# Decoder layer with 16 experts on one core: four staging buffers refilled by SyncE, first bias copied ahead, second biases in a table

## Chip, core and metric

The kernel runs on one core of a Trainium2 chip. The metric is the device time of one execution in microseconds (us); lower is better. The core's engines are named as the profile names them: PE (TensorE, matrix products), DVE (VectorE), ACT (ScalarE), POOL (GpSimd) and SP (SyncE, which only issues DMAs and waits). "fp32r" is the form of fp32 in which PE multiplies fast, with a shorter mantissa; the kernel splits every fp32 operand into a high and a low fp32r part and adds three products.

## What is computed

One pre-norm decoder layer on x of shape 32 x 128 x 256 (32 sequences of 128 tokens, width 256):

```python
x = x + attention(layernorm(x))                # 16 heads
x = x + gated_cross(layernorm(x), ctx, ctx)    # 8 heads, decay gates, group norm
x = x + experts(layernorm(x))                  # 16 experts, top 4 for each token

def experts(h):
    probs = softmax(h @ router_w + router_b)
    topw, topi = top_k(probs, 4)               # weights divided by their sum
    for e in range(16):                        # c[:, e] is 0 unless e was picked
        hmid = gelu(h @ w1[e] + b1[e])         # 256 -> 512
        out += (hmid @ w2[e] + b2[e]) * c[:, e]    # 512 -> 256
```

## The kernel before, in words

The program has three stages. **Attention** goes through 16 pairs of sequences and **cross** through 32 sequences; both are software pipelines in which every engine has its own loop and waits on semaphores. The cross stage also routes: POOL scatters each token's normalised row, with its weights and number (288 columns), to the regions of its four experts in an internal tensor `routed_rows`. The **expert stage** then works through tiles of 256 routed rows. Expert e has a number of tiles known only at run time (`t_first` holds the first tile of each); engines read four such bounds at a time (`tile_bounds`), then run four experts written out, first tile apart, further tiles in a loop. Expert u of the four uses weight set u.

One tile i runs so:
- SP (`load_rows`, L515) loads the tile's rows into `xt_rows` (L520), once PE has transposed the tile before, and its last 32 columns into `xt_meta` (L523), once DVE has copied those of the tile before. Ahead of each expert it writes a block of padding rows behind the next expert's region (L512). SP runs about two tiles ahead of PE.
- PE (`tile`, L1449) makes the hidden layer in four chunks m (`ups`), the transposes of the next tile's rows between them (`turn`, L1418), and the second product of the tile before (`downs`) in two blocks k of 128 rows. `downs` begins each block with a matmul of `ones_r` and `b2_r` (L1440), which adds the second bias: row 0 of `b2_r` is the bias's high part, row 32 its low part, the other rows are zero.
- ACT (`tile`, L1175) does the Gelu of each chunk with bias `e_b1` (L1166), copies the transposed rows to `e_xh` (L1159) and the hidden layer to `e_hh` (L1173).
- DVE (`tile`, L953) subtracts to get the low parts `e_xl` (L936) and `e_hl` (L942), and scales and evicts the result as `e_y` (L950), after waiting until the scatter of the tile before has ended (`added`).
- POOL adds `e_y` into the output rows by an indirect DMA (L613).

**Weights.** A set is w1 and w2 of one expert, 1.05 MB in two DMAs (`load_w`, L443 and L445). It arrives in one of two staging buffers of `w_in`, and is split: ACT copies it to `w_hi` in four quarters (L1046), DVE subtracts to get `w_lo` (L765). There are four split sets. Experts 0 and 1 are loaded by SP near the start of the program and split in the first eight rounds of the cross stage, expert 2 before the expert stage; the split of expert e+2 is part of the first tile of expert e. A buffer is free for the next load when DVE has ended its split (semaphore `w_lo_s`). In the kernel before, ACT issues that load: `refill(e + 1)` (L1048, called at L1191) at the start of expert e waits for the split of e+1 and loads e+3.

**Biases.** At the start of each expert ACT drains, copies four columns of `b1_sb` to `e_b1` (L1193) and drains. The second bias of an expert (256 numbers on one partition) comes with its weights (L447) and is split by DVE into `b2_r` in the first and second quarter of the weight split (L761, L764).

**Between attention and cross** every engine waits for `setup`, which DVE signals after a few small operations (L771 to L779); then the first context tiles `c_t` (L493) and `c_x` (L496) are loaded by SP.

In the trace, "b_r" is `b2_r`, "e_b" is `e_b1`, and `w_parts` are `w_hi` and `w_lo`.

Of the kernel before, what the change touches and what calls it, by code (L numbers as in the profile page):

```python
# [23 lines left out]
F32 = mybir.dt.float32  # L24
F32R = mybir.dt.float32r
# [7 lines left out]
P = 128  # L33
# [108 lines left out]
def decoder_layer(nc, x, ctx_t, w_qk_t, w_v_t, w_o_t, gate_w_t, gate_b, gn_w, gn_b,  # L142
                  router_w, router_b, w1, b1, w2, b2, consts, row_ids, out):
    stack = ExitStack()
    with stack:
# [157 lines left out]
        cleared = step("cleared", 8)  # L303
# [51 lines left out]
        w_in = sb("w_in", [P, 2, WN])  # L355
# [39 lines left out]
        e_b1 = sb("e_b1", [P, HC])  # L395
# [14 lines left out]
        ld_w = [step(f"ld_w{u}", 48) for u in range(2)]  # L410
# [30 lines left out]
        def load_w(engine, e, u):  # L441
# [5 lines left out]
            engine.dma_start(b2_in[:, u], b2[bass.ds(e, 1)]).then_inc(ld_w[u].sem, 16)  # L447
# [7 lines left out]
        def _(sp):  # L455
# [26 lines left out]

            load_w(sp, 0, 0)
            load_w(sp, 1, 1)
            sp.wait_ge(setup.sem, setup.at(0))

# [38 lines left out]
            def expert(e, first, end, tail_follows):  # L525
# [8 lines left out]
                load(first)  # L534
                with sp.If(end > first + 1):
                    with sp.Fori(first + 1, end) as i:
                        load(i)

            def four_experts(four, last):
# [4 lines left out]
                for u in range(4):  # L544
                    expert(4 * four + u, at[u], at[u + 1], tail_follows=not (last and u == 3))
# [12 lines left out]
        def _(pool):  # L558
# [4 lines left out]
            def attention(i, u, on, half_):  # L563
# [74 lines left out]
        def _(dve):  # L638
# [117 lines left out]
            def split_w(e, u, quarter):  # L756
# [8 lines left out]
                dve.tensor_tensor(w_lo[u][:, at], w_in[:, u % 2, at], w_hi[u][:, at].bitcast(F32), ALU.subtract  # L765
# [4 lines left out]
            dve.wait_ge(cleared.sem, cleared.at(0))  # L770
            dve.tensor_scalar(minus_bias[:], gate_bias[0:X_HEADS], -1.0, None, ALU.mult)  # L771
# [227 lines left out]
        def _(act):  # L999
# [38 lines left out]
            skewed(act, PAIRS, 4, attention)  # L1038

            def split_w(e, u, half_of_e, quarters=range(4)):  # L1040


                act.wait_ge(ld_w[u % 2].sem, ld_w[u % 2].at(half_of_e))
                for quarter in quarters:
                    at = slice(quarter * WN // 4, (quarter + 1) * WN // 4)
                    act.copy(w_hi[u][:, at], w_in[:, u % 2, at]).then_inc(w_hi_s.sem, 1)  # L1046

            def refill(e, u):  # L1048

                act.wait_ge(w_lo_s.sem, w_lo_s.at(e))  # L1050
                load_w(act, e + 2, u % 2)
# [3 lines left out]
            def cross(i, w, on, half_, quarter_):  # L1055
# [93 lines left out]
                if isinstance(i, int) and i == 6:  # L1149
                    refill(0, 0)  # L1150
# [10 lines left out]
            def hidden(i, m):  # L1161
# [4 lines left out]
                act.activation(e_h[:, m], ps_hid[m], ACT.Gelu, bias=e_b1[:, m:m + 1]).then_inc(hidden_s[m].sem, 1)  # L1166
# [8 lines left out]
            def tile(i, split=None):  # L1175

                hidden(i, 0)
                hidden(i, 1)
                hidden(i, 2)
# [3 lines left out]
                hidden(i, 3)  # L1183
# [5 lines left out]
            def expert(e, u, half_, first, end, splits, loads):  # L1189
# [327 lines left out]
```

## Time and profile before

| | |
|---|---|
| median of three runs | 991.93 us (991.79 to 992.97) |
| the profiled execution | 993.94 us, its span 992.2 us |
| mean granted clock of TensorE | 0.958 |
| PE busy | 909.6 us (92%) |
| DVE busy | 650.2 us (66%) |
| ACT busy | 598.6 us (60%) |
| POOL busy | 435.5 us (44%) |
| DMA | 100.35 MB, 101 GB/s on average |

The rows come from one profiled execution, with times from the start of its span, which is 1.7 us shorter than the execution's own time. Attention runs to about 145 us, the cross stage to 468, the expert stage to the end. "Idle before" in a row is the time that an engine stood still before an instruction, and what ended it; "issue" means that the profile shows no releaser, which for an engine's own queue of DMA issues and drains is the common case.

### The profile page before, as it was taken

To read this page: it belongs to the slowest core of one execution; us is meant where nothing else is said; L and a number is where in the kernel's file an instruction comes from. 1 tells how busy PE (TensorE), PEld (TensorE's weight loads), DVE (VectorE), ACT (ScalarE), POOL (GpSimd) and SP (SyncE) were. 2 spreads that over 40 slices of the span, in tenths; PEclk is the share of its full clock that TensorE was granted. 3 is DMA by queue.
4 is the path that set the end of the run, shared out by engine and by line. 5 is a ranking of instruction groups with operands and counts; after the bars stand their busy time and mean duration, and the time that the engine had idled before them with its cause. 6 is when DMAs were issued, how large, how long until landed. Compare 5 with 4: busy or idle time off the path is not lost.

```text
span 992.2 us, 26389 instructions
## 1 busy us (share of the span) xinstructions
PE 909.6 (92%) x7049; PEld 854.8 (86%) x7050; DVE 650.2 (66%) x2054; ACT 598.6 (60%) x1724; POOL 435.5 (44%) x593
## 2 busy tenths in 40 slices
PE   9999969999999999982869799979999999799995
PEld 6999958888888889871768799979999989799995
DVE  6777746888888888874255565556565565375553
ACT  4555536777767777762545566557665666475662
POOL 3111100255455455456134355544555555355555
PEclk9999988999999999985788999999999999999998
DMA  6400001243333333324466645665564765645554
GB/s 200 133 0 0 1 24 47 68 146 109 104 112 107 101 109 113 107 88 156 135 150 135 166 75 89 114 116 120 90 142 78 151 129 90 144 73 93 87 88 56
DMA packets 114737, 100.35 MB, mean 101 GB/s; under 512 B 31152, under 2 KB 106048, under 8 KB 114688
## 3 DMA queue, kind: packets, MB, share of 16 engines
q0 software_dynamic: 26976, 38.03, 21.4%
q1 hardware_dynamic: 76484, 47.07, 17.5%
q10 hardware_dynamic: 11228, 14.70, 4.5%
q8 instruction: 19, 0.31, 0.1%
q14 instruction: 30, 0.25, 0.1%
HBM read 52.82 MB, written 46.92 MB: 101 GB/s over the span
## 4 chain that ended last, share of the span: by engine, by line
PE 64%; DVE 9%; DMA 9%; issue 6%; ACT 3%; DVEq 3%; POOL 2%; SPq 1%; ACTq 1%; POOLq 0%
PE psum L1231 36%; DMA out_rows<-e_y,e_idx 8%; PE psum L1376 5%; PE psum L1372 3%; PE psum L1352 3%; PE psum L1418 2%; PE psum L1329 2%; PE psum L1325 2%; DVE w_parts L765 1%; PE psum L1296 1%; PE psum L1358 1%; DVE e_y L950 1%; PE psum L1340 1%; PE psum L1327 1%; PE psum L1241 1%
## 5 line engine op out<-in xcount | busy, mean ns | idle before, releaser
L1231 PE MATMUL psum<-e_xh,w_parts 128*128 (+1 forms) x1152 | 248.8, 289 | 28.1 <-DVE e_xl L936 20.1
L613 POOL DMA_INDIRECT out_rows<-e_y,e_idx x144 | 237.2, 1647 | 59.4 <-issue 56.5
L1231 PEld LDWEIGHTS psum<-e_xh,w_parts 128*128 128x128 f32 x1152 | 197.7, 195 | 31.8 <-issue 31.8
L1231 PE MATMUL psum<-w_parts,e_hh 128*128 128x256 f32 x1152 | 218.9, 285 | 1.3 <-DVE e_hl L942 1.3
L1166 ACT ACTIVATE e_h<-psum,e_b 128x256 f32<-128x256 f32 x288 | 133.1, 475 | 132.5 <-PE psum L1231 116.2
L1231 PEld LDWEIGHTS psum<-w_parts,e_hh 128*128 128x128 f32 x1152 | 177.0, 190 | 2.2 <-DVE e_hl L942 2.1
L1231 PE MATMUL psum<-e_xl,w_parts 128*128 (+1 forms) x576 | 165.1, 287 | 0.0
L1231 PE MATMUL psum<-w_parts,e_hl 128*128 128x256 f32 x576 | 161.0, 279 | 0.0
L600 POOL DMA_INDIRECT routed_rows<-pay,r_dst x128 | 125.4, 980 | 45.5 <-issue 44.6
L936 DVE TENSOR_TENSOR e_xl<-psum,e_xh 128x512 f32 (+1 forms) x73 | 50.4, 691 | 139.8 <-ACT e_xh L1159 139.8
L612 POOL TENSOR_TENSOR tick<-half 1x1 f32 (+1 forms) x144 | 43.3, 300 | 198.9 <-DVE e_y L950 178.7
L942 DVE TENSOR_TENSOR e_hl<-e_h,e_hh 128x256 fp32r<-128x256 f32 x288 | 109.6, 421 | 13.1 <-ACT e_hh L1173 13.0
L1376 PE MATMUL psum<-x_qt,c_x 128*128 128x128 f32 x512 | 115.1, 317 | 0.0
L1231 PEld LDWEIGHTS psum<-e_xl,w_parts 128*128 128x128 f32 x576 | 112.3, 195 | 0.0
L1231 PEld LDWEIGHTS psum<-w_parts,e_hl 128*128 128x128 f32 x576 | 109.0, 189 | 0.0
L1173 ACT CAST e_hh<-e_h 128x256 fp32r<-128x256 f32 x288 | 104.2, 408 | 3.5 <-issue 0.2
L1372 PE MATMUL psum<-v_c,x_c 128*128 128x33 f32 x512 | 82.0, 244 | 0.4 <-DVE x_c L849 0.2
L1372 PEld LDWEIGHTS psum<-v_c,x_c 128*128 128x128 f32 x512 | 77.6, 192 | 1.2 <-DVE x_c L849 0.3
L1376 PEld LDWEIGHTS psum<-x_qt,c_x 128*128 128x128 f32 x512 | 78.4, 195 | 0.0
L950 DVE TENSOR_SCALAR e_y<-psum,e_wt 128x256 f32<-128x256 f32 x144 | 69.1, 480 | 0.8 <-issue 0.4
L1418 PE MATMUL psum<-cst,xt_rows 128*128 128x128 f32 x292 | 44.8, 277 | 15.6 <-DMA xt_rows<-routed_rows 15.6
L1159 ACT CAST e_xh<-psum 128x512 f32 (+1 forms) x73 | 42.9, 587 | 24.9 <-PE psum L1418 20.7
(198 smaller groups left out, 1823.0 us busy)
## 6 DMA issues: line engine op xcount, KB each, us to landing
xt_rows<-routed_rows SPq DMA_DIRECT2D x73, 256.0 KB
w_in<-w ACTq DMA_DIRECT2D x28, 512.0 KB
routed_rows<-pad SPq DMA_DIRECT2D x16, 288.0 KB, 2.9
res<-x SPq DMA_DIRECT2D x16, 256.0 KB, 2.8
c_t<-ctx_t SPq DMA_DIRECT2D x32, 128.0 KB
c_x<-ctx_t SPq DMA_DIRECT2D x128, 32.0 KB
out_rows<-res SPq DMA_DIRECT2D x32, 128.0 KB
xt_meta<-routed_rows SPq DMA_DIRECT2D x73, 32.0 KB
```

The costliest lines, as they stand in the source:

```text
L600: pool.indirect_dma_start(routed, bass.IndirectOffsetOnAxis(ap=r_dst[:, slot, k:k + 1], axis=0), pay[:, slot, :], None).then_inc(scatter[s ...
L612: pool.tensor_tensor(tick[0:1, bass.ds(BLOCKS * i + k, 1)], half[0:1, 0:1], half[0:1, 0:1], ALU.add)
L613: pool.indirect_dma_start(out, bass.IndirectOffsetOnAxis(ap=e_idx[k][:], axis=0), e_y[k][:], None, compute_op=ALU.add).then_inc(added[k].s ...
L936: dve.tensor_tensor(e_xl[:, now].rearrange("p a c r -> p (a c) r"), ps_x, e_xh[:, now].rearrange("p a c r -> p (a c) r").bitcast(F32), ALU ...
L942: dve.tensor_tensor(e_hl[:, m], e_h[:, m], e_hh[:, m].bitcast(F32), ALU.subtract).then_inc(h_lo[m].sem, 1)
L950: dve.tensor_scalar(e_y[k][:], ps_y[k], e_wt[:, bass.ds(i % 2, 1), k, bass.ds(e, 1)].rearrange("p a b -> p (a b)"), None, ALU.mult).then_i ...
L1166: act.activation(e_h[:, m], ps_hid[m], ACT.Gelu, bias=e_b1[:, m:m + 1]).then_inc(hidden_s[m].sem, 1)
L1173: act.copy(e_hh[:, m], e_h[:, m]).then_inc(gelu[m].sem, 1)
L1231: mm = pe.matmul(out_, a, b, start=(first and n == 0), stop=(last and n == len(todo) - 1))
L1372: mm = pe.matmul(ps_h[u][:, h], x_c[:, h], v_c[:, u, h], start=True, stop=True)
L1376: mm = pe.matmul(ps_s[:, h], c_x[:, v, h // 4, h % 4], x_qt[:, v, h // 4], start=True, stop=True)
L1418: mm = pe.transpose(ps_x[:, c, k * P:(k + 1) * P], xt_rows[:, k, c * P:(c + 1) * P], ident)
```

## The change

Four edits, all on how weights and biases reach the experts:

1. `w_in` has four buffers, one for each weight set of a group of four. SP loads experts 0 and 1 near the start, 2 and 3 after `setup`, and expert e+4 in the course of expert e, behind the loads for its first tile, once the split of e has ended. ACT issues no weight loads.
2. The second biases of all experts are loaded at once, 4096 numbers on one partition, into the memory of staging buffers 2 and 3. ACT copies them to row 0 of a table `b2_r` after attention, DVE subtracts into row 32 in two halves before it signals `setup`. The two small DVE operations for each expert go.
3. `ones_r` and `b2_r` have 33 rows in place of 128; PE takes the expert's 256 columns of the table by a register, and adds the bias behind the first three products.
4. `e_b1` has four places; ACT copies the bias of expert e+1 at the start of expert e, without drains.

On SP, at the start of the cross stage, there stood before

```order
L481 DMA gw<-gate_w_t 128x6x16
L443 DMA w_in<-w1 128x2x512
L445 DMA w_in<-w2 128x4x256
L447 DMA b2_in<-b2 1x256
L443 DMA w_in<-w1 128x2x512
L445 DMA w_in<-w2 128x4x256
L447 DMA b2_in<-b2 1x256
L493 DMA c_t<-ctx_t 128x2x128 [waits setup]
L496 DMA c_x<-ctx_t 32x2x128 x4
```

and now

```order
L483 DMA gw<-gate_w_t 128x6x16
L485 DMA w_in<-b2 1x4096
L446 DMA w_in<-w1 128x2x512
L448 DMA w_in<-w2 128x4x256
L446 DMA w_in<-w1 128x2x512
L448 DMA w_in<-w2 128x4x256
L446 DMA w_in<-w1 128x2x512 [waits setup]
L448 DMA w_in<-w2 128x4x256
L446 DMA w_in<-w1 128x2x512
L448 DMA w_in<-w2 128x4x256
L498 DMA c_t<-ctx_t 128x2x128
L501 DMA c_x<-ctx_t 32x2x128 x4
```

Two weight sets stand between the wait for `setup` and the first context tile. On ACT, at the start of an expert, there stood before

```order
L443 DMA w_in<-w1 128x2x512 [waits w_lo_s]
L445 DMA w_in<-w2 128x4x256
L447 DMA b2_in<-b2 1x256
L1193 COPY e_b1<-b1_sb 128x4
L1166 ACTIVATE e_h<-psum,e_b1 128x256 [waits h_lo0,up0]
```

and now

```order
L1192 COPY e_b1<-b1_sb 128x4 [waits b1_s]
L1164 REGISTER_ALU
L1167 ACTIVATE e_h<-psum,e_b1 128x256 [waits h_lo0,up0]
L1167 ACTIVATE e_h<-psum,e_b1 128x256 [waits h_lo1,up1]
L1167 ACTIVATE e_h<-psum,e_b1 128x256 [waits h_lo2,up2]
```

The wait for `w_lo_s` has left ACT. It stands on SP now, behind the rows of the expert's first tile and in front of those of the next:

```order
L525 ISA [waits rows_t,tail]
L525 DMA xt_rows<-routed_rows 128x2x256
L528 ISA [waits rows_meta]
L528 DMA xt_meta<-routed_rows 128x2x32
L446 DMA w_in<-w1 128x2x512 [waits w_lo_s]
L448 DMA w_in<-w2 128x4x256
L543 REGISTER_ALU
L543 COMPARE_AND_BRANCH
L544 UNCONDITIONAL_BRANCH
L525 ISA [waits rows_t,tail]
L525 DMA xt_rows<-routed_rows 128x2x256
```

The diff, cut to its core:

```diff
-        b2_in = sb("b2_in", [1, 2, DIM])
-        b2_r = [sb(f"b2_r{k}", [P, DIM], F32R) for k in range(4)]
-        ones_r = sb("ones_r", [P, P], F32R)
+        b2_r = sb("b2_r", [33, EXPERTS, DIM], F32R)
+        ones_r = sb("ones_r", [33, P], F32R)
-        w_in = sb("w_in", [P, 2, WN])
+        w_in = sb("w_in", [P, 4, WN])
+        b2_in = w_in[0:1, 2:4, :].rearrange("p a (e d) -> p (a e) d", d=DIM)
-        e_b1 = sb("e_b1", [P, HC])
+        e_b1 = sb("e_b1", [P, 4, HC])
...
 (SP, near the start)
-            load_w(sp, 0, 0)
-            load_w(sp, 1, 1)
+            sp.dma_start(b2_in, b2.rearrange("(a e) d -> a e d", a=1)).then_inc(ld_b2.sem, 16)
+            for e in range(2):
+                load_w(sp, e, e)
             sp.wait_ge(setup.sem, setup.at(0))
+            for e in (2, 3):
+                load_w(sp, e, e)
...
 (SP, expert)
                 load(first)
+                if refills:
+                    sp.wait_ge(w_lo_s.sem, w_lo_s.at(e))
+                    load_w(sp, e + 4, u)
...
 (POOL, in attention)
-                    for k in range(4):
-                        pool.memset(b2_r[k][:].bitcast(F32), 0.0).then_inc(cleared.sem, 1)
+                    pool.memset(b2_r[:].bitcast(F32), 0.0).then_inc(cleared.sem, 1)
...
 (DVE, split_w)
-                if quarter == 0:
-                    dve.tensor_copy(b2_r[u][0:1, :], b2_in[:, u % 2])
-                if quarter == 1:
-                    dve.wait_ge(w_lo_s.sem, w_lo_s.at(e, 1))
-                    dve.tensor_tensor(b2_r[u][32:33, :], b2_in[:, u % 2], b2_r[u][0:1, :].bitcast(F32), ALU.subtract)
...
 (DVE, before setup)
+            dve.wait_ge(b2_hi.sem, b2_hi.at(0))
+            for half_ in range(2):
+                at = slice(half_ * EXPERTS // 2, (half_ + 1) * EXPERTS // 2)
+                dve.tensor_tensor(b2_r[32:33, at], b2_in[:, at], b2_r[0:1, at].bitcast(F32), ALU.subtract)
...
 (ACT, after attention)
+            act.wait_ge(ld_b2.sem, ld_b2.at(0))
+            act.copy(b2_r[0:1], b2_in).then_inc(b2_hi.sem, 1)
...
 (ACT, expert)
-                if loads:
-                    refill(e + 1, (u + 3) % 4)
-                act.drain()
-                act.copy(e_b1[:], b1_sb[:, bass.ds(e, 1)].rearrange("p a m -> p (a m)"))
-                act.drain()
+                act.wait_ge(b1_s.sem, b1_s.at(e))
+                if follows:
+                    act.copy(e_b1[:, (u + 1) % 4], b1_sb[:, bass.ds(e + 1, 1)].rearrange("p a m -> p (a m)")
+                             ).then_inc(b1_s.sem, 1)
...
 (PE, downs)
-                        pe.matmul(ps_y[k], ones_r[:], b2_r[u][:], start=True, stop=False)
...
+                    if m == 0:
+                        pe.matmul(ps_y[k], ones_r[:], b2_r[:, bass.ds(e, 1)].rearrange("p a d -> p (a d)"),
+                                  start=False, stop=False)
```

## Rows read from the trace of the kernel before

**Rows 1.** Windows, expert stage: stretch, us, busy (xcount) by engine, clock, DMA share, GB/s.

```profile
476.00:992.00 516.00, 472.19 (x3888) 466.17 (x3888) 288.78 (x870) 306.93 (x717) 261.12 (x288) 0.97 0.58 111
```

**Rows 2.** List of waits, 466 to 992: us in total, times, longest us.

```profile
ACT e_b L1193 <- issue: 50.4, 13, 8.0
...
PE psum L1231 <- DVE e_xl L936: 20.1, 10, 5.4
PE psum L1418 <- DMA xt_rows<-routed_rows: 15.6, 3, 11.4
```

**Rows 3.** Chain of waits, 500 to 520: start, length (us), what.

```profile
501.96 1.91 DVE w_parts L765 x3
...
505.52 0.19 ACT e_b L1193
```

**Rows 4.** Timeline of PE: start, length (us), what, idle before, releaser.

```profile
489.44 0.28 PE L1231 MATMUL psum<-e_xh,w_parts 128*128 x1
...
492.36 0.60 PE L1418 MATMUL psum<-cst,xt_rows 128*128 128x128 f32 x4
...
508.69 0.57 PE L1231 MATMUL psum<-e_xh,w_parts 128*128 x1 [5.17 <-DVE e_xl L936]
...
513.36 0.60 PE L1418 MATMUL psum<-cst,xt_rows 128*128 128x128 f32 x4
...
519.30 0.58 PE L1231 MATMUL psum<-e_xh,w_parts 128*128 x1 [2.40 <-DVE e_xl L936]
...
570.25 0.58 PE L1231 MATMUL psum<-e_xh,w_parts 128*128 x1 [5.36 <-DVE e_xl L936]
...
651.16 0.60 PE L1418 MATMUL psum<-cst,xt_rows 128*128 128x128 f32 x4
...
655.75 0.38 PE L1231 MATMUL psum<-e_xh,w_parts 128*128 x1 [1.05 <-DVE e_xl L936]
```

**Rows 5.** Single program lines: ns least/median/most, first and last start (us).

```profile
L761 DVE CAST b_r<-b_in x16: 273/277/367, 148.0 to 877.5; 1x256 fp32r<-1x256 f32 x16
...
L764 DVE TENSOR_TENSOR b_r<-b_in,b_r x16: 415/415/440, 155.0 to 878.5; 1x256 fp32r<-1x256 f32 x16
...
L1036 ACT CAST a_z2hi<-psum x16: 585/585/585, 21.5 to 139.1; 128x512 fp32r<-128x512 f32 x16
...
L572 POOL MEMSET c_x<- x1: 1807/1807/1807, 14.6 to 14.6; 128x2048 f32 x1
```

**Rows 6.** DMA from 640 to 650: GB/s in 40 slices; scatter queue: packets, MB.

```profile
GB/s 49 57 57 168 225 246 262 320 156 4 66 0 49 156 90 295 393 344 295 311 275 201 168 221 275 301 275 258 306 260 186 194 212 229 246 266 250 209 160 4
...
q0 software_dynamic: 425, 0.39, 29.4%
```

**Rows 7.** Timeline of ACT, DVE, SP and PE between attention and cross.

```profile
139.10 0.58 ACT L1036 CAST a_z2hi<-psum 128x512 fp32r<-128x512 f32 x1 [3.10 <-PE psum L1296]
...
143.43 0.69 DVE L709 TENSOR_TENSOR res<-res,psum 128x512 f32<-128x512 f32 x1 [3.02 <-PE psum L1231]
...
145.03 0.37 SPq L493 DMA_DIRECT2D c_t<-ctx_t  x1
...
148.68 1.07 PE L1352 MATMUL psum<-x_qt,gw_t 128*40 128x128 f32 x4 [0.46 <-ACT x_qt L1073]
```

**Rows 8.** DMA from 144 to 152: GB/s in 40 slices of 0.2 us.

```profile
GB/s 0 0 0 0 0 0 0 0 0 0 51 90 317 305 318 292 228 315 243 156 164 82 123 156 277 200 95 110 67 82 85 49 128 3 0 0 0 0 0 0
```

**Rows 9.** Timeline of SP: issues of one tile's rows and meta columns.

```profile
645.32 0.37 SPq L520 DMA_DIRECT2D xt_rows<-routed_rows  x1
651.23 0.37 SPq L523 DMA_DIRECT2D xt_meta<-routed_rows  x1
```

**Rows 10.** DMA issues of the whole program: KB each, us to landing.

```profile
cst<-consts SPq DMA_DIRECT2D x1, 64.0 KB, 4.5
```

**Rows 11.** DMA from 30 to 40: GB/s in 40 slices of 0.25 us.

```profile
GB/s 176 180 107 47 85 79 69 8 58 77 95 187 149 179 138 295 385 385 385 361 348 365 369 336 381 176 258 320 369 385 373 385 385 373 381 385 275 258 74 20
```

**Rows 12.** Chain of waits, 150 to 200, cross stage.

```profile
188.58 0.44 DVE b_r L764
```

More of the change, by code:

```diff
@@ L408, in decoder_layer @@
         ps_x = banks[HC + BLOCKS].rearrange("p (c r) -> p c r", c=CH)
-        ld_w = [step(f"ld_w{u}", 48) for u in range(2)]
+        ld_w = [step(f"ld_w{u}", 32) for u in range(4)]
+        ld_b2 = step("ld_b2", 16)
+        b2_hi = step("b2_hi")
+        b1_s = step("b1_s")
         w_hi_s = step("w_hi_s", 4)
@@ L523, in load_rows, with expert @@
                 sp.dma_start(xt_meta[:], from_[:, :, DIM:PAY]).then_inc(ld_meta.sem, 16)
-            def expert(e, first, end, tail_follows):
+            def expert(e, u, first, end, tail_follows, refills):
                 if tail_follows:
@@ L544, in four_experts @@
                 for u in range(4):
-                    expert(4 * four + u, at[u], at[u + 1], tail_follows=not (last and u == 3))
+                    expert(4 * four + u, u, at[u], at[u + 1], tail_follows=not (last and u == 3), refills=not last)
             write_tail(0)
@@ L1038, in _, with split_w @@
             skewed(act, PAIRS, 4, attention)
-            def split_w(e, u, half_of_e, quarters=range(4)):
-                act.wait_ge(ld_w[u % 2].sem, ld_w[u % 2].at(half_of_e))
+            act.wait_ge(ld_b2.sem, ld_b2.at(0))
+            act.copy(b2_r[0:1], b2_in).then_inc(b2_hi.sem, 1)
+            def split_w(e, u, four_of_e, quarters=range(4)):
+                act.wait_ge(ld_w[u].sem, ld_w[u].at(four_of_e))
                 for quarter in quarters:
                     at = slice(quarter * WN // 4, (quarter + 1) * WN // 4)
[L1046 to L1051, printed above, removed]
+                    act.copy(w_hi[u][:, at], w_in[:, u, at]).then_inc(w_hi_s.sem, 1)
             act.wait_ge(setup.sem, setup.at(0))
@@ L1165, in hidden @@
                     act.wait_ge(h_lo[m].sem, h_lo[m].at(i - 1))
-                act.activation(e_h[:, m], ps_hid[m], ACT.Gelu, bias=e_b1[:, m:m + 1]).then_inc(hidden_s[m].sem, 1)
+                act.activation(e_h[:, m], ps_hid[m], ACT.Gelu, bias=e_b1[:, u, m:m + 1]).then_inc(hidden_s[m].sem, 1)
             def high_half(i, m):
@@ L1173, in high_half, with tile @@
                 act.copy(e_hh[:, m], e_h[:, m]).then_inc(gelu[m].sem, 1)
[L1175 to L1179, printed above, removed]
+            def tile(i, u, split=None):
+                for m in range(3):
+                    hidden(i, u, m)
                 rows(i + 1)
@@ L1182, in tile @@
                     split_w(*split, [0])
-                hidden(i, 3)
+                hidden(i, u, 3)
                 for m in range(HC):
@@ L1187, in tile, with expert @@
                     split_w(*split, [1, 2, 3])
-            def expert(e, u, half_, first, end, splits, loads):
-                if loads:
-                    refill(e + 1, (u + 3) % 4)
-                act.drain()
-                act.copy(e_b1[:], b1_sb[:, bass.ds(e, 1)].rearrange("p a m -> p (a m)"))
-                act.drain()
-                tile(first, (e + 2, (u + 2) % 4, half_ + 1) if splits else None)
+            def expert(e, u, four_, first, end, splits, follows):
+                act.wait_ge(b1_s.sem, b1_s.at(e))
+                if follows:
+                    act.copy(e_b1[:, (u + 1) % 4], b1_sb[:, bass.ds(e + 1, 1)].rearrange("p a m -> p (a m)")
+                             ).then_inc(b1_s.sem, 1)
+                tile(first, u, (e + 2, (u + 2) % 4, four_ + (u + 2) // 4) if splits else None)
                 with act.If(end > first + 1):
                     with act.Fori(first + 1, end) as i:
-                        tile(i)
-            refill(1, 1)
+                        tile(i, u)
             act.wait_ge(ld_b1.sem, ld_b1.at(0))
+            act.copy(e_b1[:, 0], b1_sb[:, 0]).then_inc(b1_s.sem, 1)
             act.wait_ge(store.sem, store.at(SEQS - 1))
-            split_w(2, 2, 1)
+            split_w(2, 2, 0)
             act.wait_ge(tiling.sem, tiling.at(0))
@@ L1210, in four_experts @@
                     begun = not (isinstance(four, int) and four == 0 and u == 0)
-                    expert(4 * four + u, u, 2 * four + u // 2, at[u], at[u + 1],
-                           splits=begun and (not last or u < 2), loads=begun and (not last or u == 0))
+                    expert(4 * four + u, u, four, at[u], at[u + 1],
+                           splits=begun and (not last or u < 2), follows=not (last and u == 3))
             four_experts(0, False)
@@ L1459, in tile @@
                 if has(i - 1):
[L1460 removed]
+                    downs(i - 1, e_before, u_before, 0, (2, 3))
                 ups(i, u, 3)
                 if has(i - 1):
[L1463 removed]
+                    downs(i - 1, e_before, u_before, 1, range(HC))
             def expert(e, u, first, end):
[L1466 removed]
+                tile(first, e, u, e - 1, (u + 3) % 4)
                 with pe.If(end > first + 1):
                     with pe.Fori(first + 1, end) as i:
[L1469 removed]
+                        tile(i, e, u, e, u)
             pe.wait_ge(tiling.sem, tiling.at(0))
```

23 lines of the change are left out of this document (8 added, 15 removed).

## The prediction

> **What bounds the kernel now.** I read the busy shares by stage first [rows 1]: in the expert stage proper, 476 to 992 us, PE is busy 472.2 of 516 us. A saving must end PE's idle time there, 44 us, or its slow matmuls. The list of waits [rows 2] names the causes: PE waits 20.1 us for DVE's `e_xl` (L936) and 15.6 us for rows from memory (11.4 of them once, before the first tile), and ACT sits idle 50.4 us before the copy of the first bias (L1193), 13 times, up to 8.0 us.
>
> The chain of waits around one gap [rows 3] shows how those belong together. DVE ends the split of a weight set at 503.86 (501.96 + 1.90). Only then may ACT issue the refill of that buffer: three DMAs and a drain later it copies the bias (505.52), then come three Gelus and the copy of the rows, DVE makes their low half, and PE, which was done at 503.52 (508.69 - 5.17), starts the next tile at 508.69. So ACT stands behind `w_lo_s`, a wait that only the refill needs. It hurts after an expert with one tile, where the split ends late. PE's timeline [rows 4] has three such gaps: 5.17, 2.40 and 5.36 us. After such a gap the matmuls run at the lower clock: from the start of a tile to its transposes (L1418) is 2.92 us at full clock (489.44 to 492.36) but 4.67 us after the first gap (508.69 to 513.36). I take those 1.75 us for the others too.
>
> **Experts with one tile: ACT no longer waits.** The refill moves to SP, the bias is already there. What is late next is DVE, which makes `e_xl` only after its split. The split gets shorter by its two operations on the second bias, 0.28 and 0.42 us [rows 5], together 0.7.
> - First pair of gaps (508.69, 519.30). DVE's split ends at 503.2, `e_xl` takes 0.7, PE starts at about 504.05: 0.5 us of gap in place of 5.17. But a new wait appears: SP's refill for expert 7 needs `w_lo_s` of expert 3, and that is this same split. Queued on SP behind that wait are the rows of the next tile. Weights and rows now go together, 1.05 + 0.29 MB. Speeds: in the window from 640 us [rows 6] one weight set, 0.39 MB of scatter and one set of rows (0.26 + 0.03 MB) moved between 643.5 and 649.8, 1.7 MB at 270 GB/s. A DMA issued at 145.03 [rows 7] had its bytes flowing 1.4 us later [rows 8]. So: 503.2 + 1.4 + 1.34/0.27 = 509.6, while PE wants the rows at 504.05 + 2.92 = 507.0: a stall of 2.6 us at L1418. The rest of a tile is 3.5 us (from 513.36 to 516.90, that is 519.30 - 2.40), so the next tile starts at 513.1, not at 519.30: 6.2 us, and it runs at full clock, 1.75 us. I take 0.25 off for a slower clock after the new stall: **7.7 us gained** (4 if DVE is held by its scatters, 9 without the stall).
> - Third gap (570.25). With the same 0.5 us left of 5.36 it gives 4.9 us, and 1.75 for the clock. Tiles that follow more closely wait more for the scatters, 0.5 off: **6.1 us gained** (4 to 7).
> - Four gaps of about 1.1 us, the first at 655.75 [rows 4], the others at 744, 797 and 811, end with `e_xl` straight behind a split. Each shrinks by 0.7: **2.8 us gained** (1 to 4).
> - Where every engine reads the next four tile bounds, the gaps stay. ACT's refill and bias copy before long experts go too, but PE has no gap there; nothing counted. The bias matmul moves behind the first three products and gets its address from a register, as the products around it have; nothing counted.
>
> **Weights in front of rows.** At an expert's start SP issues its first rows, waits for DVE before the meta columns, issues the refill, then the next rows. In long experts the meta issue comes late (651.23 for rows issued at 645.32 [rows 9]), so the weights leave right before the next rows instead of well before them on another queue. The window from 640 us again: weights issued from 644.4, bytes from 645.8, 1.7 MB at 270 GB/s to 652.1; PE's transposes of those rows began at 651.16 [rows 4]. That is 0.9 us of stall. Of the eight experts 4 to 11, the two first ones behind a reading of bounds have their meta columns early and pay nothing; six pay 0.9: **5.4 us lost** (0 to 14). One queue works in order, as the first loads show: 64 KB issued behind 512 KB took 4.5 us to land [rows 10], though at 300 GB/s they alone need 0.2 us.
> The Trainium skill speaks against this term: its page DMA: Bandwidth & Descriptors, section Issuing engines are not separate DMA queues, says that the DMAs of all issuing engines share the same 16 DMA engines and that another issuer only saves the sequencer's time. By it, moving the refill from ACT to SP loses nothing here; that is the second rival.
>
> **The start of the cross stage.** The table of second biases is made between the two stages. ACT's copy of 1x4096 takes at most 8 x 0.585 = 4.7 us by its copies of 512 elements [rows 5] and less, since one instruction pays the fixed part once. Its last attention copy ends at 139.68 [rows 7], so it is done by 144.4 at the latest; DVE's last addition ends at 144.12, so this is hidden. DVE's two subtractions of 1x2048: 0.415 us for 256 elements [rows 5] and 0.69 for 512 [rows 7] make 2.3 us each, 4.5 together. Nothing hides them: `setup` is signalled after them, and PE, ACT, SP and DVE's own statistics wait for it. **4.5 us lost** (4 to 5). POOL's memset of 33x4096 (3.6 us by 1.81 for 2048 columns [rows 5]) stands in attention, where POOL has two small operations for each pair of sequences and waits for the rest; nothing counted (3.6 us if it were late for one pair).
> Then SP: staging buffers 2 and 3 hold the raw biases until `setup`, so 2.1 MB are issued after it and before the first `c_t`, which was issued at 145.03 and used from 148.68 on [rows 7]. With `setup` at 149.5 and bytes from 150.9, 2.23 MB at the 355 GB/s that the same weights reached between 34 and 39 us [rows 11] end at 157.2, and `c_t` has landed at 157.4. PE wants it at 148.68 + 4.5 = 153.2. **4.2 us lost** (0 if the queue doesn't hold it, 6 if POOL's write of the padding rows takes its share). The later steps hang on the gates made from `c_t`, so the shift stays.
> DVE's small bias operations in the first eight rounds go, and they stand in the chain there [rows 12]: two pairs of 0.7 us, less the first 0.3, **1.1 us gained**.
>
> **Sum.** Experts: 7.7 + 6.1 + 2.8 - 5.4 = 11.2 gained. Cross stage: 4.5 + 4.2 - 1.1 = 7.6 lost. Net 3.6 us off the profiled execution's 993.94, so 990.3. The median of the three runs, 991.93, is 2.0 below that execution, which gives **988.3**.
>
> **Rivals.**
> - *Slower: weights hold up the rows.* If a weight set beside scatters takes 5.5 us and not 3.9, each of the six starts stalls 2.5 us, and expert 3 another 1.6: 9.6 + 1.6 = 11.2 us more, 999.5 as a median. It turns the sign from a stall of 0.9 + 3.6/6 = 1.5 us for each start. For it: DMA is busy 58% of the expert stage [rows 1]. Against: rows had 5.8 us from issue to use.
> - *The queue costs nothing.* Rows and weights share engines either way: 5.4 + 2.6 us less in the experts gives 980.3; if `c_t` isn't held either, 976.1. The 64 KB load [rows 10] speaks against it.
> - *DVE takes ACT's place.* It makes the next `e_xl` only behind its split, and its split behind two waits for scatters. If these hold the tiles after short experts, the 13.8 us of the three gaps become 9: 4.8 more, 993.1 as a median, no change.
>
> **Chances.** The forecast, 984.5 to 992, 44%; the free queue, in part or whole, 18%; DVE in ACT's place 16%; weights ahead of rows 22%. A measurement here tells about 0.2%, 2 us, from no change, and the forecast's own band reaches across that: faster by more 52%, within 22%, slower 26%. The range, 978 to 999.5, leaves out the free queue in whole (7%) and the worst of the stalls (11%).
>
> **What would show it.** Right: PE's idle time before the first cross transposes grows by 4.5 us and a wait of about 4 us for `c_t` follows; in the experts no PE gap above 1 us stands behind `e_xl`, L1193's idle time is near nothing, and PE's waits for `xt_rows` rise from 3 to about ten, 0.5 to 2.6 us each. Wrong: those waits above 15 us besides the first, or none new; `setup` late by other than 4.5 us; DVE waiting for scatters before the tiles after short experts.

## The result, and the profile after

The changed kernel takes **1035.54 us** (median of four runs, 1033.38 to 1036.2) where the kernel before takes 992.45 (four runs, 991.79 to 994.47): a ratio of 1.0424, interval 1.0405 to 1.0442. The forecast was 988.3 with a range of 978.0 to 999.5; the measured time is 36 us above its upper end.

The profiled execution has a span of 1033.6 us, 41.4 more than before. Its first expert tile starts 11.96 us later (488.41 for 476.45), and from there to the end takes 545.2 us where it took 515.75: 29.4 us more. The window of the expert stage, columns as in [rows 1]:

```profile
488.41:1033.60 545.19, 522.18 (x3888) 481.60 (x3888) 283.56 (x844) 310.10 (x716) 267.57 (x288) 0.98 0.55 103
```

PE is *busy* 50.0 us longer than in [rows 1], with the same 3888 matmuls and a clock no lower (0.98 for 0.97). Its idle time fell from 43.8 to 23.0 us. So the lost time does not show as a wait; it lies inside matmuls. The list of waits after the change, 466 us to the end, answers to [rows 2]:

```profile
DVE e_idx L955 <- DMA out_rows<-e_y,e_idx: 27.6, 27, 2.6
...
PE psum L1417 <- DMA xt_rows<-routed_rows: 17.3, 5, 11.8
...
ACT e_b L1192 <- issue: 11.5, 4, 3.4
...
PE psum L1230 <- DVE e_xl L942: 2.7, 2, 1.9
```

What the change aimed at did happen: ACT's idle time before the first bias fell from 50.4 us in 13 places to 11.5 in 4 (the readings of tile bounds), and PE's waits for `e_xl` from 20.1 to 2.7 us. Where the time went shows in PE's timeline of one steady tile, from its transposes (L1417) to the next ones, columns as in [rows 4]:

```profile
630.07 0.60 PE L1417 MATMUL psum<-cst,xt_rows 128*128 128x128 f32 x4
...
632.17 0.28 PE L1230 MATMUL psum<-w_parts,e_hl 128*128 128x256 f32 x1
632.37 0.38 PE L1443 MATMUL psum<-b_r,ones_r 33*128 x1
632.68 0.50 PE L1230 MATMUL psum<-w_parts,e_hh 128*128 128x256 f32 x2
633.02 0.28 PE L1230 MATMUL psum<-w_parts,e_hl 128*128 128x256 f32 x1
...
637.19 0.60 PE L1417 MATMUL psum<-cst,xt_rows 128*128 128x128 f32 x4
```

A tile takes 7.12 us. In the kernel before it took 6.32, as these rows of its PE timeline show:

```profile
581.20 0.60 PE L1418 MATMUL psum<-cst,xt_rows 128*128 128x128 f32 x4
...
583.06 0.28 PE L1440 MATMUL psum<-b_r,ones_r 128*128 128x256 f32 x1
583.17 0.40 PE L1231 MATMUL psum<-w_parts,e_hh 128*128 128x256 f32 x2
...
587.52 0.60 PE L1418 MATMUL psum<-cst,xt_rows 128*128 128x128 f32 x4
```

Neither tile has an idle gap. In the old one a matmul starts about every 0.12 us, and behind the bias matmul (0.28 us long, most of it overlapping its neighbours) the next one starts after 0.11. In the new one 0.85 us pass from the `e_hl` product ahead of the bias matmul (632.17) to the one behind it (633.02); the same four matmuls with 128 rows take 0.47 (below, first experiment). That is 0.4 us for each bias matmul, two to a tile: the 0.80. The matmul has 33 rows instead of 128, and *less* data costs more. Over 72 tiles it makes 57 us, an estimate that takes every tile as this one.

The start of the cross stage, which answers to [rows 7], is 12.04 us late at PE's first gates (160.72 for 148.68):

```profile
140.88 3.60 ACT L1046 CAST b_r<-w_in 1x4096 fp32r<-1x4096 f32 x1
...
144.72 0.69 DVE L716 TENSOR_TENSOR res<-res,psum 128x512 f32<-128x512 f32 x1 [3.02 <-PE psum L1230]
145.44 4.48 DVE L776 TENSOR_TENSOR b_r<-w_in,b_r 1x2048 fp32r<-1x2048 f32 x2
...
150.94 0.37 SPq L446 DMA_DIRECT2D w_in<-w  x1
...
153.09 0.66 SPq L498 DMA_DIRECT2D c_t<-ctx_t  x1
...
160.72 1.05 PE L1351 MATMUL psum<-x_qt,gw_t 128*40 128x128 f32 x4 [6.59 <-DMA c_t<-ctx_t]
```

ACT's copy ends at 144.48, hidden as forecast. DVE's two subtractions take 4.48 us, the forecast's 4.5. The wait for `c_t` is 6.59 us, not 4.2. And DVE's last addition of attention is already 1.29 us late (144.72 for 143.43). That comes from one place, at the start of attention:

```profile
29.48 3.74 POOL L585 MEMSET b_r<- 33x4096 f32 x1
...
29.67 3.63 DVE L670 CAST tri_before<-cst 128x128 bf16<-128x128 f32 x1
...
29.81 3.50 DVE L683 TENSOR_TENSOR a_z2lo<-psum,a_z2hi 128x512 fp32r<-128x512 f32 x1
```

In the kernel before, the same cast took 0.42 us beside four short memsets:

```profile
29.92 1.37 POOL L578 MEMSET b_r<- 128x256 f32 x4
...
30.11 0.42 DVE L663 CAST tri_before<-cst 128x128 bf16<-128x128 f32 x1
```

### The profile page after: what moved, and what is told of

Its sections match the earlier page's. It is cut to its first block, busy times and chain, and to the rows that moved or that the text cites. A ratio compares the mean times of both kernels' runs of the same rounds, so it can differ in the third digit from the quotient of the medians.

```text
span 1033.6 us, 26341 instructions
## 1 busy us (share of the span) xinstructions
PE 959.2 (93%) x7049; PEld 869.5 (84%) x7050; DVE 649.6 (63%) x2024; ACT 605.2 (59%) x1725; POOL 445.9 (43%) x590
## 4 chain that ended last, share of the span: by engine, by line
PE 72%; DMA 8%; DVE 7%; issue 4%; DVEq 3%; POOL 3%; ACT 2%; SPq 1%; POOLq 0%; ACTq 0%
PE psum L1230 42%; PE psum L1375 5%; DMA out_rows<-e_y,e_idx 5%; PE psum L1443 3%; PE psum L1371 3%; PE psum L1417 3%; PE psum L1351 3%; PE psum L1328 2%; PE psum L1324 2%; PE psum L1357 1%; PE psum L1295 1%; DMA xt_rows<-routed_rows 1%; PE psum L1326 1%; POOL routed_rows L607 1%; PE psum L1339 1%
## 5 line engine op out<-in xcount | busy, mean ns | idle before, releaser
L620 POOL DMA_INDIRECT out_rows<-e_y,e_idx x144 | 233.8, 1623 | 49.9 <-issue 48.0
L1230 PE MATMUL psum<-e_xh,w_parts 128*128 (+1 forms) x1152 | 244.4, 285 | 9.2 <-issue 6.5
L1230 PE MATMUL psum<-w_parts,e_hh 128*128 128x256 f32 x1152 | 242.1, 300 | 0.8 <-DVE e_hl L948 0.6
L1167 ACT ACTIVATE e_h<-psum,e_b 128x256 f32<-128x256 f32 x288 | 135.2, 474 | 164.5 <-PE psum L1230 157.8
L1230 PEld LDWEIGHTS psum<-e_xh,w_parts 128*128 128x128 f32 x1152 | 194.9, 192 | 10.4 <-issue 10.3
L942 DVE TENSOR_TENSOR e_xl<-psum,e_xh 128x512 f32 (+1 forms) x73 | 50.4, 691 | 176.7 <-ACT e_xh L1160 176.7
L619 POOL TENSOR_TENSOR tick<-half 1x1 f32 (+1 forms) x144 | 49.9, 346 | 231.5 <-DVE e_y L956 199.2
L948 DVE TENSOR_TENSOR e_hl<-e_h,e_hh 128x256 fp32r<-128x256 f32 x288 | 115.2, 422 | 39.1 <-ACT e_hh L1174 37.7
L1174 ACT CAST e_hh<-e_h 128x256 fp32r<-128x256 f32 x288 | 109.0, 406 | 33.2 <-PE psum L1230 33.2
L1417 PE MATMUL psum<-cst,xt_rows 128*128 128x128 f32 x292 | 44.8, 277 | 17.3 <-DMA xt_rows<-routed_rows 17.3
```

The costliest lines, as they stand in the source:

```text
L619: pool.tensor_tensor(tick[0:1, bass.ds(BLOCKS * i + k, 1)], half[0:1, 0:1], half[0:1, 0:1], ALU.add)
L620: pool.indirect_dma_start(out, bass.IndirectOffsetOnAxis(ap=e_idx[k][:], axis=0), e_y[k][:], None, compute_op=ALU.add).then_inc(added[k].s ...
L942: dve.tensor_tensor(e_xl[:, now].rearrange("p a c r -> p (a c) r"), ps_x, e_xh[:, now].rearrange("p a c r -> p (a c) r").bitcast(F32), ALU ...
L948: dve.tensor_tensor(e_hl[:, m], e_h[:, m], e_hh[:, m].bitcast(F32), ALU.subtract).then_inc(h_lo[m].sem, 1)
L1174: act.copy(e_hh[:, m], e_h[:, m]).then_inc(gelu[m].sem, 1)
L1230: mm = pe.matmul(out_, a, b, start=(first and n == 0), stop=(last and n == len(todo) - 1))
```

## The experiments

Theory: the bias matmul with 33 rows costs 0.4 us each, and that is most of the loss; the rest is the start of the cross stage and weights issued ahead of rows on SP. Rivals: the matmul's new place behind the first products, or its address from a register, costs the time; or the weights do. Medians of before in the three batches are 994.26 (seven runs), 994.22 (19) and 993.86 (15); each ratio is against its own. The changed kernel itself was timed only beside the four runs of 992.45, so a difference in us from it is about 1.8 us too small; the ratios are free of that.

**Table and ones with 128 rows.** Everything else as changed; place and register address stay.

```diff
-        b2_r = sb("b2_r", [33, EXPERTS, DIM], F32R)
-        ones_r = sb("ones_r", [33, P], F32R)
+        b2_r = sb("b2_r", [128, EXPERTS, DIM], F32R)
+        ones_r = sb("ones_r", [128, P], F32R)
```

> The changed kernel with the bias table and the ones on 128 rows again (rows 1 to 31 and 33 to 127 zero), the rest as changed. Theory A, the shape: a matmul over 33 rows between matmuls over 128 rows costs PE 0.4 us each in this place, 0.80 us for a tile (a steady tile lasts 7.12 us in the changed kernel and 6.32 before). Then the tile is back at 6.32 us and the time falls by 72 x 0.80 = 57 us, to about 978, less what the longer tiles had hidden, so 978 to 990. Theory B, the place in the sum or the address from a register: the tile stays at 7.12 us and the time at 1035.

**1002.46 us** (four runs, 1000.35 to 1005.04), ratio 1.0075 (1.0046 to 1.0104): 33.1 us of the 43 come back by this alone (by the ratios 34.6). The bias matmul's own row, ns least, median and most:

```profile
L1443 PE MATMUL psum<-b_r,ones_r x144: 277/280/415, 495.5 to 991.7; 128*128 x130, 128*128 128x256 f32 x14
```

and its place in PE's timeline:

```profile
633.29 0.28 PE L1230 MATMUL psum<-w_parts,e_hl 128*128 128x256 f32 x1
633.40 0.28 PE L1443 MATMUL psum<-b_r,ones_r 128*128 x1
633.52 0.40 PE L1230 MATMUL psum<-w_parts,e_hh 128*128 128x256 f32 x2
633.76 0.28 PE L1230 MATMUL psum<-w_parts,e_hl 128*128 128x256 f32 x1
```

0.12 us between matmuls again, with the same place and the same register: both rivals fall. But the time lies 12 us above the 978 to 990 that the shape theory expected. Of 57 us of tile time only 33 came back. In this run's expert stage PE is busy 475.2 of 515.0 us, 47 less than after the change, and idle 39.8, 17 more, so the shorter tiles run into other waits. Two of them, the first DVE's and the second PE's:

```profile
DVE e_idx L955 <- DMA out_rows<-e_y,e_idx: 86.6, 73, 3.6
...
PE psum L1417 <- DMA xt_rows<-routed_rows: 29.0, 11, 11.9
```

**The kernel before with a bias matmul of 33 rows.** The tables stay as they were and only a slice is read, in the old place at the head of a block.

```diff
-                        pe.matmul(ps_y[k], ones_r[:], b2_r[u][:], start=True, stop=False)
+                        pe.matmul(ps_y[k], ones_r[0:33], b2_r[u][0:33], start=True, stop=False)
```

> The kernel before with one edit: the bias matmul reads 33 rows of its two operands in place of 128, at its old place ahead of the products and with its old fixed address. Theory A (shape): the steady tile goes from 6.32 to about 7.1 us and the time from 992 to 1030 to 1049. Theory B (place or register): 6.32 us and 992.

**1025.17 us** (two runs), ratio 1.0311 (1.0273 to 1.0349): 30.9 us from one slice, 5 us less than the 1030 at which the expectation began. A steady tile takes 7.05 us (587.08 to 594.13) and not 6.32.

```profile
L1440 PE MATMUL psum<-b_r,ones_r x144: 375/381/579, 482.9 to 1013.2; 33*128 33x256 f32 x144
```

The same loss from the other side, with neither the move nor the register: the shape is the cause.

**65 rows.**

```diff
-        b2_r = sb("b2_r", [33, EXPERTS, DIM], F32R)
-        ones_r = sb("ones_r", [33, P], F32R)
+        b2_r = sb("b2_r", [65, EXPERTS, DIM], F32R)
+        ones_r = sb("ones_r", [65, P], F32R)
```

> The changed kernel with the bias table and the ones on 65 rows. If only shapes of up to 64 rows cost PE the extra time, the tile lasts 6.32 us and the time is that of the version with 128 rows. If any shape under 128 rows does, it lasts 7.12 us and the time is 1035.

**1004.63 us** (two runs), ratio 1.0104 (1.0069 to 1.0139), within the spread of the 128-row run.

```profile
L1443 PE MATMUL psum<-b_r,ones_r x144: 281/283/415, 496.2 to 991.0; 65*128 x130, 65*128 65x256 f32 x14
```

So it isn't that the shape differs from its neighbours': 65 rows among 128 cost nothing, 33 rows cost 0.4 us. Where between 33 and 65 the cost begins was not measured. The Trainium skill, page TensorEngine Tiling (Array Packing), section Key Properties, says that a change of the tiling mode drains TensorE. Its rule fits the trace (33 rows: 0.85 us across four matmuls; 65 rows 0.48, 128 rows 0.47), but no run here shows the mode itself.

**Context tiles before the weights.** Weight sets 2 and 3 are issued behind the context tiles of the first two rounds.

```diff
-            for e in (2, 3):
-                load_w(sp, e, e)
...
+                if isinstance(i, int) and i == 1:
+                    load_w(sp, 2, 2)
+                    load_w(sp, 3, 3)
                 if on(4):
                     sp.wait_ge(h_out.sem, h_out.at(i - 4))
```

> The changed kernel with weight sets 2 and 3 issued behind the first two rounds' context tiles instead of ahead of them. If the queue works in order, PE's wait of 6.6 us for the first context tile goes and the cross stage starts 6 to 7 us earlier, 1029. If the two sets only share the engines with the context tiles, they still do for the second round and little changes: 1033 to 1035.

**1029.06 us** (two runs), ratio 1.035 (1.0314 to 1.0385), 6.5 us less than the changed kernel (7.3 by the ratios). The wait is gone; PE is now released by ACT:

```profile
151.25 0.37 SPq L496 DMA_DIRECT2D c_t<-ctx_t  x1
...
154.91 1.07 PE L1352 MATMUL psum<-x_qt,gw_t 128*40 128x128 f32 x4 [0.46 <-ACT x_qt L1077]
```

6.59 us of wait on the path are about 6.5 us of the run: the shift stays to the end, as the prediction had it, at 1.6 times its size.

**The refill back on ACT**, in the 128-row kernel: ACT issues the weights of e+4 at the start of expert e. It waits for a split that ended long ago, since there are four buffers.

```diff
 (SP, expert)
-                if refills:
-                    sp.wait_ge(w_lo_s.sem, w_lo_s.at(e))
-                    load_w(sp, e + 4, u)
...
 (ACT, expert)
+                if refills:
+                    act.wait_ge(w_lo_s.sem, w_lo_s.at(e))
+                    load_w(act, e + 4, u)
                 tile(first, u,
```

> The version with 128 bias rows (1002.5 us), with one edit more: ACT issues the refill of expert e+4 at the start of expert e, on its own queue, in place of SP; four buffers and everything else stay, and the split that the refill waits for has nearly always ended. Theory C, the order on SP's queue: rows no longer stand behind weights, PE's waits for rows beyond the first fall from 17 us back to about 4 (as before), and the clock gets some of its low stretches back: 986 to 991. Theory D, the engines are shared either way and the weights merely come at another time: the waits stay near 17 us and the time at 1000 to 1003.

**993.94 us** (ten runs, 992.33 to 996.88), ratio 0.9998 (0.9972 to 1.0024): 8.5 us less than with the refill on SP. That is what a cost of weights ahead of rows asks for. It lies between what the two theories expected (986 to 991, and 1000 to 1003), and fits two explanations: another queue, or another moment. Expert 3, which the prediction singled out, lets both be seen. With the refill on SP (128 rows), the timelines have

```profile
512.32 2.49 DVE L767 TENSOR_TENSOR w_parts<-w_in,w_parts 128x512 fp32r<-128x512 f32 x4
...
514.84 0.38 SPq L446 DMA_DIRECT2D w_in<-w  x1
...
516.33 0.38 SPq L525 DMA_DIRECT2D xt_rows<-routed_rows  x1
...
522.20 1.12 PE L1417 MATMUL psum<-cst,xt_rows 128*128 128x128 f32 x4 [3.19 <-DMA xt_rows<-routed_rows]
```

The split ends at 514.81, the refill leaves at 514.84, and behind it the rows: the stall that the prediction put at 2.6 us here is 3.19. With the refill on ACT the rows leave at 513.67 and PE doesn't wait:

```profile
513.67 0.37 SPq L525 DMA_DIRECT2D xt_rows<-routed_rows  x1
...
519.66 0.60 PE L1417 MATMUL psum<-cst,xt_rows 128*128 128x128 f32 x4
```

**The refill on SP, one expert later, in the same place.** Expert e loads the weights of e+3, so the split waited for (that of e-1) ended long before; the weights still stand right in front of the next rows.

```diff
-                if refills:
-                    sp.wait_ge(w_lo_s.sem, w_lo_s.at(e))
-                    load_w(sp, e + 4, u)
+                if refills:
+                    refill(e - 1, (u + 3) % 4)
```

> The kernel after with 128 rows (1002.5 us), SP's refill moved one expert later: expert e loads the weights of e+3, still behind the meta columns of its first tile and in front of the next tile's rows, still on SP's queue, but the split that it waits for ended an expert earlier. Theory P (place): what SP's refill costs beside ACT's, 8.5 us, is partly the wait for the split (the rows of the tile used at 522.2 were issued at 516.33, 1.5 us behind the end of a split at 514.81, and PE stood still for 3.19 us, then at the lower clock) and partly weights issued right in front of rows. This run takes away the first alone: 997 to 999.5 us, and no stall above 1 us at the third expert. Theory Q (the issuing queue): whatever is issued on SP holds up the rows behind it: 1001 to 1004 us.

**1002.47 us** (median of six runs), ratio 1.0085 (1.0055 to 1.0115), where 997 to 999.5 was expected of the place theory and 1001 to 1004 of the queue; five runs lie between 998.03 and 1004.33, one took 1319.41. The stall of 3.19 us is gone, but others grew: PE's waits for rows sum to 26.4 us in 11 places, for 29.0. The largest stands behind expert 5's load:

```profile
551.46 0.39 SPq L446 DMA_DIRECT2D w_in<-w  x1
...
553.57 0.40 SPq L517 DMA_DIRECT2D routed_rows<-pad  x1
554.35 0.54 SPq L525 DMA_DIRECT2D xt_rows<-routed_rows  x1
...
561.96 1.11 PE L1421 MATMUL psum<-cst,xt_rows 128*128 128x128 f32 x4 [3.70 <-DMA xt_rows<-routed_rows]
```

Taken alone, this run would speak for the queue, and against the wait for the split as a cost of its own.

**The refill on SP, between the first tile's rows and its meta columns.** As the run before (`between` is that refill, for an expert's first tile), but SP's wait for DVE ahead of the meta columns now stands between the weights and the next rows.

```diff
                 sp.dma_start(xt_rows[:], from_[:, :, 0:DIM]).then_inc(ld_rows.sem, 16)
+                if between is not None:
+                    between()
                 if has(i - 1):
                     sp.wait_ge(rows_meta.sem, rows_meta.at(i - 1))
```

> As the run before, but the refill stands between the first tile's rows and its meta columns, whose wait for DVE then keeps the weights 1 to 6 us ahead of the next rows, on the same SP queue. Theory P: both costs go, 992 to 996 us, as with the refill on ACT (993.9). Theory Q: the queue is the same, so 1000 to 1004 us.

**988.44 us** (ten runs, 986.08 to 992.79), ratio 0.9947 (0.9931 to 0.9964), below what either theory expected. Same engine, same queue, same DMAs, moved past one wait: 14.0 us. It beats the refill on ACT by 5.5. SP's and PE's timelines at the same expert 5:

```profile
541.04 0.38 SPq L525 DMA_DIRECT2D xt_rows<-routed_rows  x1
542.04 0.38 SPq L446 DMA_DIRECT2D w_in<-w  x1
...
546.21 0.37 SPq L530 DMA_DIRECT2D xt_meta<-routed_rows  x1
...
548.66 0.38 SPq L525 DMA_DIRECT2D xt_rows<-routed_rows  x1
...
553.33 0.60 PE L1422 MATMUL psum<-cst,xt_rows 128*128 128x128 f32 x4
```

The weights leave 6.6 us ahead of the next rows (542.04 to 548.66) and not 2.9 (551.46 to 554.35), PE doesn't wait for those, and its waits for rows fall to

```profile
PE psum L1422 <- DMA xt_rows<-routed_rows: 19.4, 5, 11.2
```

from 29.0 in 11. The theory of the issuing queue falls: what counts is the place of the refill. The Trainium skill, page DMA: Bandwidth & Descriptors, section Issuing engines are not separate DMA queues, says that DMAs of all issuers interleave on the same 16 engines, and these runs agree in that the weights are no slower from SP (988.44) than from ACT (993.94). But that didn't make the order on SP free, as the prediction's rival concluded from it.

Two things changed with the place, and the runs don't part them. The weights were further ahead of the rows (6.6 us for 2.9). And SP no longer issues them between the meta columns and the next rows, so these left 2.45 us behind the meta columns (546.21 to 548.66) and not 3.92 (550.43 to 554.35). Both are seen: the rows came 1.5 us sooner behind the meta columns, and were used 4.7 us after their issue without a wait, where they had taken 7.6.

Of the 14.0 us, 9.4 are idle time of PE in the expert stage (39.8 to 30.4) and 4.6 busy time (475.2 to 470.6), with the same 3888 matmuls. Behind the stalls of 3.19 and 3.80 us in the 128-row run the granted clock stood at 0.50, the lower level, 1.2 GHz (522 to 524 and 566 to 569 us). With the refill in its new place it was 1.00 at the same tiles (515.7 to 521.7 and 553.3 to 559.3).

**The memset in 16 pieces**, in the 128-row kernel.

```diff
-                    pool.memset(b2_r[:].bitcast(F32), 0.0).then_inc(cleared.sem, 1)
+                    for k in range(EXPERTS):
+                        pool.memset(b2_r[:, k].bitcast(F32), 0.0).then_inc(cleared.sem, 1)
```

> The version with 128 bias rows, and POOL's memset of the table in 16 pieces of 256 columns in place of one of 4096. In the changed kernel a DVE copy to bf16 (0.42 us before) lasts 3.63 us, to the end of that memset. If the long memset holds DVE, DVE goes on after one piece at most, and the last addition of attention ends 1.2 us or more earlier than in the version with one memset; whole time 1001. If the delay has another cause (the table's size, the loads at that time), it stays.

In the 128-row kernel one memset takes 3.73 us and DVE's cast beside it 3.63, as with 33 rows. In 16 pieces it takes 4.75 us, the cast is back at its old length, and the last addition of attention starts at 143.47 (143.43 before the change, 144.51 with 128 rows and one memset):

```profile
29.90 4.75 POOL L586 MEMSET b_r<- 128x256 f32 x16
...
30.11 0.42 DVE L671 CAST tri_before<-cst 128x128 bf16<-128x128 f32 x1
...
143.47 0.69 DVE L717 TENSOR_TENSOR res<-res,psum 128x512 f32<-128x512 f32 x1 [3.02 <-PE psum L1231]
```

The timed median is 1002.2 us (four runs, 998.38 to 1003.52), ratio 1.0089 (1.0067 to 1.0112), not to be told from 1002.46: about 1 us at the end of attention is shown by the rows, not by the times.

**All together.** 128 rows, memset in pieces, context tiles first, and the low halves of the second biases subtracted in DVE's idle time in the last rounds of attention. First with the refill on ACT:

```diff
+            def low_b2(quarters):
+                for q in quarters:
+                    dve.wait_ge(b2_hi.sem, b2_hi.at(0, q // 2 + 1))
+                    at = slice(q * EXPERTS // 4, (q + 1) * EXPERTS // 4)
+                    dve.tensor_tensor(b2_r[32:33, at], b2_in[:, at], b2_r[0:1, at].bitcast(F32), ALU.subtract)
...
 (DVE, attention)
+                if isinstance(i, int) and i == PAIRS + 3:
+                    low_b2((0, 1))
...
+                if isinstance(i, int) and i == PAIRS + 3:
+                    low_b2((2, 3))
```

> The version of e6_actq with three edits more: the memset in 16 pieces, weight sets 2 and 3 issued behind the first two rounds' context tiles, and the making of the bias table moved into gaps of DVE in the last rounds of attention (two of four subtractions ahead of the last two waits there), so that nothing of it stands between attention and setup. If the start of the cross stage costs what the trace shows (4.5 us of subtraction, 6.6 us of wait for the first context tile, 1.3 us of memset), this takes 11 to 12 us off e6_actq's time: near 977. If these stalls merely hid other waits, less than 6 us comes back, 982 or more.

**982.81 us** (six runs, 980.93 to 984.64), ratio 0.9887 (0.9867 to 0.9907). That is 11.1 us less than with the refill on ACT alone, where 11 to 12 was expected; the expected time near 977 assumed a faster kernel with the refill on ACT than the 993.94 measured. PE's first gates start at 148.60, as before the change. Then with the refill on SP between rows and meta columns:

> The last run's refill on SP, together with the cheaper start of the cross stage (memset in 16 pieces, weight sets 2 and 3 behind the first context tiles, the low halves of the biases made in DVE's idle time in attention), which with the refill on ACT gave 982.8 us. Theory P: the same within 0.3%, 980 to 986. Theory Q: 989 to 993, as much slower as SP's refill was.

**978.80 us** (four runs, 976.79 to 979.36), ratio 0.9851 (0.9825 to 0.9877): 15 us faster than the kernel before and 57 faster than the changed one, and 1 us below the range expected. Its expert stage takes 498.6 us, 17 less than before.

## Why the prediction was wrong

**The step that failed** is the one on the bias matmul: it "moves behind the first three products and gets its address from a register, as the products around it have; nothing counted". It priced the place and the register, and both are free (0.12 us between matmuls in the 128-row run). It didn't price the shape, though the diff says `[33, EXPERTS, DIM]` and the count was at hand: 144 matmuls. The runs show +0.4 us each, 57 us of tile time, of which 33.1 us reached the total in the changed kernel and 30.9 in the one before. The trace of before has two products with few rows, in the cross stage: L1400 with one row and 16 columns, and L1403 with 8 rows and 8 columns. In a steady round they stand among products of 128 rows (columns as in [rows 4]):

```profile
305.41 0.31 PE L1372 MATMUL psum<-v_c,x_c 128*128 128x33 f32 x2
...
305.99 0.18 PE L1400 MATMUL psum<-base_bf,ones_bf 1*128 1x16 bf16 x1
306.10 0.41 PE L1372 MATMUL psum<-v_c,x_c 128*128 128x33 f32 x2
```

The pair behind L1400 takes 0.41 us where the same pair takes 0.31 elsewhere. It is a sign of a cost to a neighbour, though a quarter of the size, and it can also come from the bf16 type of L1400. So the nearest row warned of a cost and gave no size; the term should have had a bound above. It had none, and none of the rivals held it.

With that term taken out (the 128-row run) the rest of the forecast still misses: the span is 1003.0 us, 10.8 above before's 992.2, where the terms had summed to 3.6 below. Of the 14.4 between, 3.9 are the start of the cross stage (first tile at 487.98 for 476.45, 11.5 lost where 7.6 were forecast) and 10.5 the experts (515.0 us for 515.75, 0.7 gained where 11.2 were forecast). Point by point:

- *Bias subtraction before `setup`*: 4.5 forecast, 4.48 measured. ACT's copy hidden: right, 3.60 us ending at 144.48.
- *Wait for `c_t`*: 4.2 forecast (0 to 6), 6.59 measured. The mechanism was right, shown by the run that takes it away. From the first issue to `c_t` it took 9.8 us (150.94 to 160.7) where the step had 7.9: it gave the weights the 355 GB/s of a quiet stretch, while POOL's padding rows moved in the same window; how much of the 1.9 us was theirs was not tried.
- *Memset*: nothing counted, 1.29 us measured. The prediction looked for POOL being late; it was DVE that was late, held by POOL's memset.
- *DVE's small bias operations in the first cross rounds*: 1.1 us gained forecast. The delay shrinks by 0.50 us between the first gates (12.04) and the end of the cross stage (PE's last count at 473.42 for 461.88, 11.54).
- *Weights in front of rows*: 5.4 and 2.6 us forecast, 8.0 together. The same refill moved past one wait gives 14.0 us; moved to ACT, 8.5. The mechanism was right. At the six starts that it named the waits sum to 6.5 us (3.80 once, 0.36 to 0.96 four times, none once), expert 3's is 3.19, and one of 1.78 at expert 2 was not named. What it left out is the lower clock behind the stalls, except for 0.25 us: of the 14.0 us, 4.6 are busy time. The count was about right: ten waits besides the first, 17.1 us (29.0 - 11.9), as "from 3 to about ten, 0.5 to 2.6 us each", the largest 3.8. But three of them (0.56, 2.44 and 2.64 us) stand at readings of tile bounds, and two like them (1.69 and 2.53) were there before. The term is 6.0 us above the forecast, past the 3.6 from which, by the slower rival, it turns the sign, and short of that rival's 11.2: had the matmul cost nothing, that rival would have been right in its sign, with the cross stage and ACT's point below adding to it.
- *ACT no longer in the way*: 7.7 + 6.1 + 2.8 us and the 2.6 of the stall left out, 19.2 without any weights in front. Measured where the weights are out of the way: expert stage 501.0 us (486.51 to 987.50) for 515.75, 14.8 gained. The gaps behind `e_xl` went as said (20.1 to 4.0 us), so the direction and place were right, the sum 4.4 too high; PE's waits for DVE's `e_hl`, 2.9 us in three, are a part that the third rival comes nearest to; the rest is not traced.

The last two points, 6.0 and 4.4 us, are the 10.5 of the experts. `c_t` (2.4 above), the memset (1.3) and the small operations (0.6) sum to 4.3 and make the 3.9 of the cross stage; in the 128-row run the wait and the memset's delay were a little shorter (6.28 and 1.08 us).

What stays open: which of the other waits absorbed which part of the 57 us of tile time (their sum is shown, 17 us of idle time; another 10 are missing because PE's busy time fell by 47 and not 57 us, at a mean clock of 0.97 for 0.98); whether the lead of the weights or the earlier issue of the rows gave more of the 14.0 us; and the waits for rows at the readings of tile bounds. None of these was tried.

## What to carry to other kernels

Price every changed operand shape as an operation of its own, smaller ones too: multiply the count by a bound from the nearest row, before asking whether its place or address matters. When a transfer is moved onto a queue in front of one that somebody waits for, ask how many us lie between the two issues, and how long the issuing itself delays the second; here an issue 3 to 4 us further ahead, out of the way of the next rows, was worth 14.0 us, and another engine 8.5. And look at a long one-off operation (a memset) for what runs beside it on other engines, not only for its own lateness.

## What the runs showed of the hardware

- A matmul of 33 rows among matmuls of 128 rows costs 0.4 us more than one of 65 or 128 rows (0.85 for 0.48 and 0.47 us across four matmuls; own duration 0.38 for 0.28). The loss counts as busy time: PE's busy share rose from 92% to 93% while the kernel got 4% slower.
- A 3.74 us POOL memset held a DVE cast to bf16 until it ended (3.63 us for 0.42), and the two operations behind it on DVE with it. The 128-row table held it as long in one memset (3.73 us) and not in 16. The causes inside the chip are not shown; the run in pieces shows only that the length of one memset matters.
- At one expert, weights issued 6.6 us ahead of rows on one queue left no wait for those rows, 2.9 us ahead left one of 3.70; the refill of every expert moved so was worth 14.0 us.
- Behind stalls of 3.19 and 3.80 us PE's granted clock stood at 0.50, where it was 1.00 at the same tiles without the stalls.
